# 2-D LSTM over diagonals: out gate apart from the other gates, kept products ahead of h's low half, a fifth bias matmul on short diagonals

## The chip, the cores and the metric

One core of a Trainium2 chip. The metric is the device time of one execution in microseconds (us), the median of several.

## The reference

Two layers on x of shape (4, 128, 128, 128), float32. Layer 0 is a gated long convolution with group norm and an output product. Layer 1, where the change lies, is a two-dimensional LSTM over the 128x128 grid (four images, 128 channels, 128 units):

```
proj(w, b)  = einsum('bijf,fu->ijbu', x, w) + b          # five times: f0, f1, i, o, c
f0 = sigmoid(pf0 + h_up   @ uf0)
f1 = sigmoid(pf1 + h_left @ uf1)
hsum = h_up + h_left
it = sigmoid(pi + hsum @ ui)
ot = sigmoid(po + hsum @ uo)
cp = tanh(pc + hsum @ uc)
c  = f0 * c_up + f1 * c_left + it * cp
h  = ot * tanh(c)
...
x = x + layer1(group_norm(x))
```

A cell needs the h and c of its upper and left neighbour, so the cells of one diagonal are independent and the 255 diagonals follow each other.

## The kernel before

Stages 1 and 2 (convolution, normalisation, output product) take the first 786 us of the span. Stage 3 is the recurrence. The 128 channels or units lie on the partitions, the cells of a diagonal side by side. A diagonal d has n cells for each image (n rises from 1 to 128 and falls again). While n <= 10 a step k is a whole diagonal (all four images); above that a diagonal is two steps, of two images each, and the two halves run alternately: step k needs the h of step k-2, not of step k-1. That makes 490 steps of 2n (or 4n) columns. Everything is written out by hand; each engine works through its own list in order and waits on semaphores.

One step k, by engine:

- TensorE (L985 on): four bias matmuls (f0, f1, i, o; L1005), 15 products of x (each fp32 product is three fp16 ones, `product`, L998), then the products of h. Their form depends on the next diagonal's length: up to 10 and above 92 cells the neighbours' sum `hsum` is formed on VectorE and used for i, o and c ("summed"); for 11 to 72 cells both neighbours are multiplied straight (24 matmuls: 16 with h's high half, then, after a wait for h's low half, 8 with that); for 73 to 92 cells fp32 matmuls on the sum `h_total` (L1018, L1022). `gates_done` is raised after o and after c.
- ScalarE (L1077 on): one sigmoid over f0, f1, i and o together (L1085), tanh of the candidate c with its bias as a per-partition operand (L1088), a copy `x_high` for three steps on (L1071), on some steps a normalisation of the next rows (L1066), and last, once the cell is there, tanh of the cell (L1096).
- VectorE (L1188 on): `new` = i * cand (L1130), `kept_sum` (L1124), `cell` (L1137), `x_low` (L1103), then, after ScalarE's tanh, `h_split` high (L1147 or L1159), `h_rows` (L1156), h's low half (`h_low`, L1168), `kept` of the next step = f0, f1 times the neighbours' cells (`kept_parts`, L1119, waits for the sigmoid of step k+1), and `hsum` (L1183) where it is used. With n <= 10 `kept` comes after `hsum`.
- GpSimd (POOL) writes finished rows back by DMA (L977) and, from diagonal 128 on, first clears a part of the row buffer (L965), for which `h_rows` of a block's first step waits.

The PSUM tile of a step holds five gates in six slots of 256 columns, two slots a bank: f0 f1 | i o | c. There are two such tiles, and step k's first matmul waits until ScalarE has read step k-2's.

`rounded_product(k)` is true where the next diagonal has 11 to 72 cells, `alternate(k)` where the next step is the other half.

Of the kernel before, what the change touches and what calls it, by code (L numbers as in the profile page):

```python
# [26 lines left out]
F32 = mybir.dt.float32  # L27
F16 = mybir.dt.float16
BF16 = mybir.dt.bfloat16
# [4 lines left out]
P = 128  # L34
# [20 lines left out]
NSIG = 4  # L55
# [20 lines left out]
def kept_buffers(nc, ctx):  # L76

    def sb(name, shape, dtype=F32):
        return ctx.enter_context(nc.sbuf_tensor(name, shape, dtype))

    return {
        "kernels": sb("kernels", [P, 2, K * K]),
        "tap_sum": sb("tap_sum", [P, 1]),
        "corner_conv": sb("corner_conv", [P, K, K * B]),
        "bias": sb("gate_bias", [P, NG]),
        "ps_scale": sb("ps_scale", [P, 1]),
        "w_split": sb("gate_w_split", [P, 2, 2, NG, P], F16),
        "w_bias": sb("gate_w_bias", [P, NSIG * P], BF16),
        "w_full": sb("gate_w_full", [P, NG, P]),
        "eye": sb("eye", [P, P]),  # L90
    }


def stage1(nc, keep, x_tiles, toeplitz, corner_x, corner_kernels, identity, lstm_w, lstm_b, lstm_b_row, conv_out, stats_out):
# [4 lines left out]
    with ExitStack() as ctx:  # L99
        def sb(name, shape):  # L100
            return ctx.enter_context(nc.sbuf_tensor(name, shape, F32))
# [21 lines left out]
        eye = keep["eye"]  # L123
        max_diag = sb("max_diag", [P, P])
        w_scale = sb("w_scale", [P, 1])
        bias_row = sb("gate_bias_row", [P, NSIG * P])
        bias_rest = sb("gate_bias_rest", [P, 2, NSIG * P])
        bias_bf = ctx.enter_context(nc.sbuf_tensor("gate_bias_bf", [P, 3, NSIG * P], BF16))

        conv_ps = [ctx.enter_context(nc.psum_tensor(f"conv_ps{r}", [P, B * TILES], F32)) for r in range(CONV_RING)]  # L130
        mean_ps = ctx.enter_context(nc.psum_tensor("mean_ps", [P, 512], F32))
# [633 lines left out]
MERGED = 10  # L765
DIRECT = 72
WHOLE = 92
GRID = 1.5 * 2.0 ** 13
BIAS_ROWS = 65


# [19 lines left out]
def stage3(nc, prepared, ln, x2_last, out):  # L791
# [10 lines left out]
    with ExitStack() as ctx:  # L802
# [21 lines left out]
        new = [sb(f"new{s}", [P, 2 * HW]) for s in range(2)]  # L824
        tanh_c = [sb(f"tanh_c{s}", [P, 2 * HW]) for s in range(2)]

        ps = [ctx.enter_context(nc.psum_tensor(f"gates_ps{s}", [P, NG + 1, 2 * HW], F32)) for s in range(2)]

        states_clear = sem("states_clear")
        x2_loaded = [sem(f"x2_loaded{s}") for s in range(X2_SLOTS)]  # L830
# [10 lines left out]
        sums_done = sem("sums_done")  # L841


        A_STEP, A_SIG, A_CAND, A_TANH = 3, 1, 2, 3
        C_STEP, C_KEPT, C_PAIR, C_CELL = 4, 1, 3, 4
        H_STEP, H_BOTH, H_LO = 3, 2, 3

# [8 lines left out]
        def columns(t, k):  # L856
            d, b0, b1 = steps[k]
            return t[:, 0:(b1 - b0) * diagonal(d)[1]]
# [131 lines left out]
        @block.tensor  # L990
        def _(pe):
            pe.wait_ge(states_clear, 1)
            for k, (d, b0, b1) in enumerate(steps):
                i0, n = diagonal(d)
                gate_ps = {g: packed(ps[k % 2][:, q, :], k) for q, g in enumerate(GATES)}

                def product(g, part, w_half, rhs, start=False, stop=False):
                    return pe.matmul(gate_ps[g], w_split[:, w_half, part, GATES.index(g), :], rhs,  # L998
                                     start=start, stop=stop, skip_group_check=True)

                if k >= 2:
                    pe.wait_ge(act_done, A_STEP * (k - 2) + A_CAND)
                for q, g in enumerate(GATES[:NSIG]):

                    pe.matmul(columns(ps[k % 2][:, q, :], k), w_bias[0:BIAS_ROWS, q * P:(q + 1) * P],  # L1005
                              columns(ones[0:BIAS_ROWS], k), start=(q % 2 == 0), stop=False, skip_group_check=True)
                pe.wait_ge(x_lo_ready, k + 1)
                x_hi, x_lo = x_half(k, 0), x_half(k, 1)
                for g in GATES:
                    product(g, 0, 0, x_hi, start=(g == "c"))  # L1010
                    product(g, 0, 0, x_lo)
                    product(g, 0, 1, x_hi)


                if before[k] is not None and whole(before[k]):
                    pe.wait_ge(h_done, H_STEP * (before[k] + 1))
                    for g, cells in zip(("f0", "f1"), neighbours(before[k])):
                        pe.matmul(gate_ps[g], w_full[:, GATES.index(g), :], cells,  # L1018
                                  start=False, stop=True, skip_group_check=True)
                    pe.wait_ge(sums_done, sums_through(before[k]))  # L1020
                    for g in ("i", "o", "c"):
                        done = pe.matmul(gate_ps[g], w_full[:, GATES.index(g), :], h_total[:, b0:b1, i0:i0 + n],  # L1022
                                         start=False, stop=True, skip_group_check=True)
                        if g != "i":
                            done.then_inc(gates_done, 1)
                    continue

                prev = h_split[(d + 1) % 2]
                if before[k] is not None:
                    pe.wait_ge(h_done, high_at(before[k]))  # L1030
                up, left = ([prev[:, half, b0:b1, i0 + q:i0 + q + n] for half in range(2)] for q in range(2))
                summing = before[k] is not None and summed(before[k])

                cells_of = {"f0": [up], "f1": [left], "i": [up, left], "o": [up, left], "c": [up, left]}
                direct = ("f0", "f1") if summing else ("f0", "f1", "i", "o", "c")
                for g in direct:
                    for hi, _ in cells_of[g]:
                        product(g, 1, 0, hi)
                        product(g, 1, 1, hi)
                if before[k] is not None:  # L1040
                    pe.wait_ge(h_done, H_STEP * before[k] + H_LO)
                for g in direct:
                    for _, lo in cells_of[g]:
                        done = product(g, 1, 0, lo, stop=(lo is cells_of[g][-1][1]))
                    if g in ("o", "c"):
                        done.then_inc(gates_done, 1)
                if summing:
                    pe.wait_ge(sums_done, sums_through(before[k]))
                    hi, lo = hsum[:, 0, b0:b1, i0:i0 + n], hsum[:, 1, b0:b1, i0:i0 + n]
                    for g in ("i", "o", "c"):  # L1050
                        product(g, 1, 0, hi)
                        product(g, 1, 1, hi)
                        done = product(g, 1, 0, lo, stop=True)
                        if g != "i":
                            done.then_inc(gates_done, 1)

        @block.scalar
        def _(act):
            def normalise(blk, b):

                d0, rows = blocks[blk]
                c0, c1 = span(blk)
                s = blk % X2_SLOTS
                act.wait_ge(x2_loaded[s], 16 * B * (blk // X2_SLOTS + 1))
                x = xhat[s][:, 0:rows, b, c0:c1]
                act.activation(x, x, ACT.Identity, bias=ln[:, 0, b:b + 1], scale=ln[:, 1, b:b + 1]  # L1066
                               ).then_inc(xhat_ready, 1)

            def x_high(k):
                act.wait_ge(xhat_ready, B * (steps[k][0] // ROWS + 1))  # L1070
                act.copy(x_half(k, 0), x_row(k)).then_inc(x_hi_ready, 1)  # L1071

            act.preload_act_table_set("sigmoid_and_others")
            for b in range(B):
                normalise(0, b)
            for k in range(AHEAD):
                x_high(k)  # L1077
            for k, (d, b0, b1) in enumerate(steps):
                i0, n = diagonal(d)
                s = k % 2  # L1080
                if k >= 2:
                    act.wait_ge(h_done, h_at(k - 2))
                act.wait_ge(gates_done, 2 * k + 1)
                cols = (b1 - b0) * n
                act.activation(gates[s][:, :, 0:cols], ps[s][:, 0:NSIG, 0:cols], ACT.Sigmoid,  # L1085
                               scale=ps_scale[:, 0:1]).then_inc(act_done, 1)
                act.wait_ge(gates_done, 2 * k + 2)
                act.activation(columns(cand[s], k), columns(ps[s][:, NSIG, :], k), ACT.Tanh,  # L1088
                               bias=bias[:, NSIG:NSIG + 1], scale=ps_scale[:, 0:1]).then_inc(act_done, 1)
                if k + AHEAD < len(steps):  # L1090
                    x_high(k + AHEAD)
                blk, row = divmod(d, ROWS)
                if b0 == 0 and 0 <= row - NORM_ROW < B and blk + 1 < len(blocks):
                    normalise(blk + 1, row - NORM_ROW)
                act.wait_ge(cell_done, C_STEP * k + C_CELL)
                act.activation(packed(tanh_c[s], k), cell[d % 2][:, b0:b1, 1 + i0:1 + i0 + n], ACT.Tanh  # L1096
                               ).then_inc(act_done, 1)

        @block.vector
        def _(dve):  # L1100
# [86 lines left out]
            for k, (d, _, _) in enumerate(steps):  # L1187
# [8 lines left out]
                if k + AHEAD < len(steps):  # L1196
                    x_low(k + AHEAD)
                h_and_its_high(k)
                h_low(k)

                if alternate(k) and not whole(k):
# [112 lines left out]
```

## Time and profile before

| | |
|---|---|
| time before, median of 3 runs (lowest to highest) | 2058.97 us (2056.87 to 2060.21) |
| the profiled execution | 2060.3 us, its span 2058.5 us |
| busy shares of the span: PE, PEld, DVE, ACT, POOL | 89%, 68%, 82%, 60%, 14% |
| stage 3 (first tanh of a cell to the last) | 786.8 to 2044.5 us of the span |
| mean granted TensorE clock | 0.945 of 2.4 GHz |

PE is TensorE's matmul, PEld its weight load, DVE VectorE, ACT ScalarE, SP the DMA queue's engine. In a timeline row the first number is the start, the second the duration (both us), then engine, source line, operation, output<-inputs, shapes and count (rows of equal kind are merged), and in square brackets the idle time of the engine before it with what ended it. "issue" is a wait that nothing in the profile explains. Small operations overlap: the next one starts before the recorded end of the last, so what one costs its engine is the distance between starts.

### The profile page before, as it was taken

To read this page: it belongs to the slowest core of one execution; us is meant where nothing else is said; L and a number is where in the kernel's file an instruction comes from. 1 tells how busy PE (TensorE), PEld (TensorE's weight loads), DVE (VectorE), ACT (ScalarE), POOL (GpSimd) and SP (SyncE) were. 2 spreads that over 40 slices of the span, in tenths; PEclk is the share of its full clock that TensorE was granted. 3 is DMA by queue.
4 is the path that set the end of the run, shared out by engine and by line. 5 is a ranking of instruction groups with operands and counts; after the bars stand their busy time and mean duration, and the time that the engine had idled before them with its cause. 6 is when DMAs were issued, how large, how long until landed. Compare 5 with 4: busy or idle time off the path is not lost.

```text
span 2058.5 us, 49450 instructions
## 1 busy us (share of the span) xinstructions
PE 1835.3 (89%) x20045; PEld 1404.1 (68%) x20045; DVE 1692.7 (82%) x4904; ACT 1244.6 (60%) x2441; POOL 294.7 (14%) x386
## 2 busy tenths in 40 slices
PE   6999999996756864799999999999999999999874
PEld 2444444442322324789999989988899899999773
DVE  4899988885767965788887899999999987888874
ACT  2777777666323323677776666666666667767662
POOL 3343434332111111000000000000000000000000
PEclk9999999998888985899999999999999999999985
DMA  7676676652899988755744333333322333335445
GB/s 308 263 274 263 274 269 268 251 217 89 314 388 393 383 326 225 119 107 95 121 79 75 78 81 83 83 80 78 75 57 60 68 78 75 60 71 95 76 77 110
DMA packets 214614, 333.69 MB, mean 162 GB/s; under 512 B 133744, under 2 KB 170992, under 8 KB 208240
## 3 DMA queue, kind: packets, MB, share of 16 engines
q1 hardware_dynamic: 195760, 238.51, 34.9%
q0 software_dynamic: 16896, 66.85, 17.8%
q10 hardware_dynamic: 1728, 25.17, 2.9%
q8 instruction: 157, 2.57, 0.5%
q14 instruction: 73, 0.60, 0.1%
HBM read 187.69 MB, written 133.96 MB: 156 GB/s over the span
## 4 chain that ended last, share of the span: by engine, by line
DVE 30%; PE 22%; ACT 5%; issue 3%; SPq 1%; POOL 1%; DMA 0%; DVEq 0%; ACTq 0%
PE gates_ps L998 14%; DVE kept L1119 5%; ACT tanh_c L1096 5%; DVE cell L1137 4%; DVE h_split L1168 4%; DVE h_rows L1156 4%; DVE kept_sum L1124 3%; PE gates_ps L1022 3%; DVE new L1130 3%; PE gates_ps L1018 2%; DVE hsum L1183 2%; DVE h_split L1159 2%; PE gates_ps L1005 2%; DVE h_split L1147 2%; SPq L943 1%
## 5 line engine op out<-in xcount | busy, mean ns | idle before, releaser
L998 PE MATMUL gates_ps<-x_split,gate_w_split 128*128 128x26 f16 (+48 forms) x7350 | 526.1, 222 | 9.8 <-issue 6.8
L998 PEld LDWEIGHTS gates_ps<-x_split,gate_w_split 128*128 128x128 f16 x7350 | 459.0, 98 | 13.6 <-issue 4.7
L240 PE MATMUL conv_ps<-x_in,toep 128*128 128x512 f32 x1024 | 458.5, 601 | 9.1 <-POOL x_in L219 8.3
L998 PE MATMUL gates_ps<-h_split,gate_w_split 128*128 128x22 f16 (+44 forms) x6942 | 399.2, 209 | 57.4 <-DVE h_split L1159 25.6
L998 PEld LDWEIGHTS gates_ps<-h_split,gate_w_split 128*128 128x128 f16 x6942 | 340.1, 98 | 81.9 <-DVE h_split L1147 31.6
L1085 ACT ACTIVATE gates<-gates_ps,ps_scale 128x144 f32<-128x144 f32 (+31 forms) x490 | 341.1, 696 | 73.6 <-PE gates_ps L998 49.2
L1096 ACT ACTIVATE tanh_c<-cell 128x36 f32<-128x36 f32 (+31 forms) x490 | 155.0, 316 | 359.8 <-DVE cell L1137 358.1
L240 PEld LDWEIGHTS conv_ps<-x_in,toep 128*128 128x128 f32 x1024 | 189.8, 190 | 231.2 <-issue 218.7
L1119 DVE TENSOR_TENSOR kept<-gates,cell 128x72 f32<-128x72 f32 (+31 forms) x490 | 212.3, 433 | 56.7 <-ACT gates L1085 53.9
L276 ACT ACTIVATE gate<-conv_ps 64x1024 f32<-64x1024 f32 x128 | 130.3, 1018 | 167.9 <-PE conv_ps L240 166.8
L1088 ACT ACTIVATE cand<-gates_ps,gate_bias,ps_scale 128x36 f32<-128x36 f32 (+31 forms) x490 | 222.8, 455 | 0.0
L977 POOL DMA_DIRECT2D out<-h_rows x32 | 38.9, 1215 | 1211.5 <-DVE h_rows L1156 658.1
L1005 PE MATMUL gates_ps<-ones,gate_w_bias 65*128 65x66 bf16 (+56 forms) x1960 | 198.2, 222 | 5.3 <-DVE ones L1107 5.3
L338 DVE TENSOR_TENSOR prod<-conv_ps,gate 64x1024 f32<-64x1024 f32 x128 | 156.1, 1220 | 56.7 <-ACT gate L276 53.9
L1156 DVE TENSOR_TENSOR h_rows<-gates,tanh_c 128x36 f32<-128x36 f32 (+31 forms) x490 | 145.0, 296 | 50.3 <-ACT tanh_c L1096 41.1
L219 POOL TENSOR_SCALAR x_in<-x_in,shift_scale 128x1152 f32<-128x1152 f32 x128 | 165.7, 1310 | 6.8 <-POOL shift_scale L214 6.8
L998 PE MATMUL gates_ps<-hsum,gate_w_split 128*128 128x186 f16 (+42 forms) x1449 | 153.9, 250 | 7.5 <-DVE hsum L1183 2.4
L1137 DVE TENSOR_TENSOR cell<-kept_sum,new 128x36 f32<-128x36 f32 (+31 forms) x490 | 146.2, 298 | 16.8
L1071 ACT CAST x_split<-xhat 128x36 f16<-128x36 f32 (+31 forms) x490 | 146.6, 300 | 0.0
L1005 PEld LDWEIGHTS gates_ps<-ones,gate_w_bias 65*128 65x128 bf16 x1960 | 138.7, 98 | 10.4 <-DVE ones L1107 5.4
L1103 DVE TENSOR_TENSOR x_split<-xhat,x_split 128x36 f16<-128x36 f32 (+31 forms) x490 | 142.8, 292 | 3.1 <-ACT x_split L1071 3.1
L1124 DVE TENSOR_TENSOR kept_sum<-kept 128x36 f32<-128x36 f32 (+31 forms) x490 | 143.2, 292 | 0.7
(118 smaller groups left out, 2147.5 us busy)
## 6 DMA issues: line engine op xcount, KB each, us to landing
x_in<-x_tiles SPq DMA_DIRECT2D x32, 2312.0 KB, 8.7
out<-h_rows POOLq DMA_DIRECT2D x31, 2048.0 KB, 14.2
conv_scratch<-soft SPq DMA_DIRECT2D x32, 1024.0 KB, 5.2
h_in<-conv_scratch SPq DMA_DIRECT2D x64, 512.0 KB, 5.4
xr_in<-x_res SPq DMA_DIRECT2D x64, 512.0 KB, 6.5
toep<-toeplitz SPq DMA_DIRECT2D x32, 512.0 KB, 9.7
out<-skewed ACTq DMA_DIRECT2D x8, 2048.0 KB, 17.5
out<-skewed_last ACTq DMA_DIRECT2D x4, 2048.0 KB, 17.6
```

The lines of the kernel that those rows point to most:

```text
L219: op = pool.tensor_scalar(xs, xs, shift_scale[s][:, 0, b:b + 1], shift_scale[s][:, 1, b:b + 1], ALU.add, ALU.mult)
L240: mm = pe.matmul(conv_ps[m % CONV_RING][:, bb * TILES:(bb + 2) * TILES], toep[g % SLOTS][:, c, right, :], rhs, start=(right == 0), stop=(r ...
L338: dve.tensor_tensor(prod[g % 2][main, c // 2], conv_ps[m % CONV_RING][main], gate[c // 2][main], ALU.mult).then_inc(prod_done, 1)
L998: return pe.matmul(gate_ps[g], w_split[:, w_half, part, GATES.index(g), :], rhs, start=start, stop=stop, skip_group_check=True)
L1005: pe.matmul(columns(ps[k % 2][:, q, :], k), w_bias[0:BIAS_ROWS, q * P:(q + 1) * P], columns(ones[0:BIAS_ROWS], k), start=(q % 2 == 0), sto ...
L1085: act.activation(gates[s][:, :, 0:cols], ps[s][:, 0:NSIG, 0:cols], ACT.Sigmoid, scale=ps_scale[:, 0:1]).then_inc(act_done, 1)
L1088: act.activation(columns(cand[s], k), columns(ps[s][:, NSIG, :], k), ACT.Tanh, bias=bias[:, NSIG:NSIG + 1], scale=ps_scale[:, 0:1]).then_i ...
L1096: act.activation(packed(tanh_c[s], k), cell[d % 2][:, b0:b1, 1 + i0:1 + i0 + n], ACT.Tanh).then_inc(act_done, 1)
L1119: dve.tensor_tensor(packed(kept[k % 2], k), packed(gates[k % 2][:, 0:2], k), up_left, ALU.mult).then_inc(cell_done, 1)
L1124: dve.tensor_tensor(columns(kept_sum[k % 2], k), columns(kept[k % 2][:, 0], k), columns(kept[k % 2][:, 1], k), ALU.add).then_inc(cell_done, 1)
L1137: dve.tensor_tensor(cell[d % 2][:, b0:b1, 1 + i0:1 + i0 + n], packed(kept_sum[k % 2], k), packed(new[k % 2], k), ALU.add).then_inc(cell_do ...
L1156: dve.tensor_tensor(h_here(k), o, t, ALU.mult).then_inc(h_done, H_STEP if whole(k) else 1)
```

## The change

ScalarE's sigmoid is split: f0, f1 and i first, then tanh of the candidate, then the sigmoid of o as an instruction of its own. TensorE finishes i, c, o in this order and raises `gates_done` after each of the three. The PSUM tile gets eight slots (four banks), with f0 f1 | i | c | o each in its own bank where ScalarE reads apart. On steps with 11 to 72 cells on the next diagonal, VectorE does `kept_parts(k + 1)` before `h_low(k)` instead of after it. On diagonals of up to 40 cells the candidate's bias comes by a fifth bias matmul, and the tanh takes no bias operand; the bias tables of stage 1 grow from 512 to 640 columns for that.

```diff
+NARROW = 40
+PS_SLOT = {"f0": 0, "f1": 1, "i": 2, "c": 4, "o": 6}
...
-        ps = [ctx.enter_context(nc.psum_tensor(f"gates_ps{s}", [P, NG + 1, 2 * HW], F32)) for s in range(2)]
+        ps = [ctx.enter_context(nc.psum_tensor(f"gates_ps{s}", [P, 8, 2 * HW], F32)) for s in range(2)]
...
-        A_STEP, A_SIG, A_CAND, A_TANH = 3, 1, 2, 3
+        G_STEP, G_SIG, G_CAND, G_OUT = 3, 1, 2, 3
+        A_STEP, A_SIG, A_CAND, A_OUT, A_TANH = 4, 1, 2, 3, 4
...
                 if k >= 2:
-                    pe.wait_ge(act_done, A_STEP * (k - 2) + A_CAND)
-                for q, g in enumerate(GATES[:NSIG]):
-
-                    pe.matmul(columns(ps[k % 2][:, q, :], k), w_bias[0:BIAS_ROWS, q * P:(q + 1) * P],
-                              columns(ones[0:BIAS_ROWS], k), start=(q % 2 == 0), stop=False, skip_group_check=True)
+                    pe.wait_ge(act_done, A_STEP * (k - 2) + A_OUT)
+                by_matmul = GATES if n <= NARROW else GATES[:NSIG]
+                for q, g in enumerate(by_matmul):
+
+                    pe.matmul(columns(ps[k % 2][:, PS_SLOT[g], :], k), w_bias[0:BIAS_ROWS, q * P:(q + 1) * P],
+                              columns(ones[0:BIAS_ROWS], k), start=(g != "f1"), stop=False, skip_group_check=True)
...
-                direct = ("f0", "f1") if summing else ("f0", "f1", "i", "o", "c")
+                direct = ("f0", "f1") if summing else ("f0", "f1", "i", "c", "o")
...
-                    if g in ("o", "c"):
+                    if g not in ("f0", "f1"):
                         done.then_inc(gates_done, 1)
...
-                act.wait_ge(gates_done, 2 * k + 1)
+                act.wait_ge(gates_done, G_STEP * k + G_SIG)
                 cols = (b1 - b0) * n
-                act.activation(gates[s][:, :, 0:cols], ps[s][:, 0:NSIG, 0:cols], ACT.Sigmoid,
+                act.activation(gates[s][:, 0:3, 0:cols], ps[s][:, 0:3, 0:cols], ACT.Sigmoid,
                                scale=ps_scale[:, 0:1]).then_inc(act_done, 1)
-                act.wait_ge(gates_done, 2 * k + 2)
-                act.activation(columns(cand[s], k), columns(ps[s][:, NSIG, :], k), ACT.Tanh,
-                               bias=bias[:, NSIG:NSIG + 1], scale=ps_scale[:, 0:1]).then_inc(act_done, 1)
+                act.wait_ge(gates_done, G_STEP * k + G_CAND)
+                if n <= NARROW:
+                    act.activation(columns(cand[s], k), columns(ps[s][:, PS_SLOT["c"], :], k), ACT.Tanh,
+                                   scale=ps_scale[:, 0:1]).then_inc(act_done, 1)
+                else:
+                    act.activation(columns(cand[s], k), columns(ps[s][:, PS_SLOT["c"], :], k), ACT.Tanh,
+                                   bias=bias[:, NSIG:NSIG + 1], scale=ps_scale[:, 0:1]).then_inc(act_done, 1)
+                act.wait_ge(gates_done, G_STEP * k + G_OUT)
+                act.activation(columns(gates[s][:, 3], k), columns(ps[s][:, PS_SLOT["o"], :], k), ACT.Sigmoid,
+                               scale=ps_scale[:, 0:1]).then_inc(act_done, 1)
...
                 h_and_its_high(k)
+                if rounded_product(k) and alternate(k):
+                    kept_parts(k + 1)
+                    h_low(k)
+                    continue
                 h_low(k)
```

On VectorE, at the turn from 30 to 31 cells, before (`h_split<-gates` is h's high half, `h_split<-h_rows` its low half, `kept` the products of the next step):

```order
L1147 TENSOR_TENSOR h_split<-gates,tanh_c 128x2x30 [waits act_done]
L1156 TENSOR_TENSOR h_rows<-gates,tanh_c 128x2x30
L1168 TENSOR_TENSOR h_split<-h_rows,h_split 128x2x30 [waits h_done]
L1119 TENSOR_TENSOR kept<-gates,cell 128x2x62 [waits act_done]
L1130 TENSOR_TENSOR new<-gates,cand 128x62 [waits act_done]
```

and now:

```order
L1154 TENSOR_TENSOR h_split<-gates,tanh_c 128x2x30 [waits act_done]
L1163 TENSOR_TENSOR h_rows<-gates,tanh_c 128x2x30
L1126 TENSOR_TENSOR kept<-gates,cell 128x2x62 [waits act_done]
L1175 TENSOR_TENSOR h_split<-h_rows,h_split 128x2x30 [waits h_done]
L1137 TENSOR_TENSOR new<-gates,cand 128x62 [waits act_done]
```

The `kept` operation, which waits for ScalarE's sigmoid, now stands between `h_rows` and the low half, which waits for `h_rows`.

On ScalarE, one step of 31 cells, before:

```order
L1085 ACTIVATE gates<-gates_ps,ps_scale 128x4x62 [waits gates_done,h_done]
L1088 ACTIVATE cand<-gates_ps,gate_bias,ps_scale 128x62 [waits gates_done]
L1071 CAST x_split<-xhat 128x2x33 [waits xhat_ready]
L1096 ACTIVATE tanh_c<-cell 128x62 [waits cell_done]
```

and now:

```order
L1085 ACTIVATE gates<-gates_ps,ps_scale 128x3x62 [waits gates_done,h_done]
L1089 ACTIVATE cand<-gates_ps,ps_scale 128x62 [waits gates_done]
L1095 ACTIVATE gates<-gates_ps,ps_scale 128x62 [waits gates_done]
L1071 CAST x_split<-xhat 128x2x33 [waits xhat_ready]
L1103 ACTIVATE tanh_c<-cell 128x62 [waits cell_done]
```

The first sigmoid has three gates in place of four, the candidate reads no `gate_bias`, and the out gate's sigmoid is a fourth instruction ahead of the copy.

## Rows read from the trace of the kernel before

**Rows 1.** Busy time by stretch: start:end and length, engines' busy (instructions), clock, DMA.

```profile
core 0: us, PE busy (x) PEld busy (x) DVE busy (x) ACT busy (x) POOL busy (x), PEclk, DMA share, GB/s
...
816.00:918.40 102.40, 87.20 (x2588) 81.01 (x2585) 80.35 (x481) 67.35 (x255) 4.49 (x4) 0.87 0.65 116
918.40:960.70 42.30, 42.21 (x938) 40.39 (x935) 36.89 (x175) 31.26 (x95) 1.53 (x2) 1.00 0.70 130
960.70:1061.10 100.40, 100.40 (x1784) 100.37 (x1782) 86.60 (x337) 69.30 (x178) 3.59 (x3) 1.00 0.50 88
1061.10:1174.20 113.10, 113.10 (x1176) 111.32 (x1175) 90.15 (x285) 80.19 (x172) 2.41 (x2) 1.00 0.46 89
1174.20:1660.40 486.20, 478.81 (x4814) 435.15 (x4813) 449.35 (x1276) 314.92 (x603) 14.06 (x14) 1.00 0.35 73
...
1914.60:2020.00 105.40, 84.11 (x2542) 77.42 (x2539) 80.36 (x483) 65.42 (x257) 7.83 (x8) 0.86 0.51 87
```

**Rows 2.** Timeline of VectorE at 31 and 32 cells.

```profile
885.36 0.22 DVE L1147 TENSOR_TENSOR h_split<-gates,tanh_c 128x62 f16<-128x62 f32 x1 [0.18 <-ACT tanh_c L1096]
885.50 0.22 DVE L1156 TENSOR_TENSOR h_rows<-gates,tanh_c 128x62 f32<-128x62 f32 x1
885.75 0.22 DVE L1168 TENSOR_TENSOR h_split<-h_rows,h_split 128x62 f16<-128x62 f32 x1
885.89 0.28 DVE L1119 TENSOR_TENSOR kept<-gates,cell 128x128 f32<-128x128 f32 x1
886.10 0.22 DVE L1130 TENSOR_TENSOR new<-gates,cand 128x64 f32<-128x64 f32 x1
...
887.03 0.23 DVE L1147 TENSOR_TENSOR h_split<-gates,tanh_c 128x64 f16<-128x64 f32 x1 [0.18 <-ACT tanh_c L1096]
```

**Rows 3.** Timeline of ScalarE over the same step.

```profile
885.07 0.26 ACT L1096 ACTIVATE tanh_c<-cell 128x62 f32<-128x62 f32 x1 [0.62 <-DVE cell L1137]
885.23 0.46 ACT L1085 ACTIVATE gates<-gates_ps,ps_scale 128x256 f32<-128x256 f32 x1
885.59 0.40 ACT L1088 ACTIVATE cand<-gates_ps,gate_bias,ps_scale 128x64 f32<-128x64 f32 x1
...
886.74 0.26 ACT L1096 ACTIVATE tanh_c<-cell 128x64 f32<-128x64 f32 x1 [0.62 <-DVE cell L1137]
```

**Rows 4.** Timeline of TensorE's weight loads over the same step.

```profile
885.63 0.78 PEld L998 LDWEIGHTS gates_ps<-h_split,gate_w_split 128*128 128x128 f16 x24 [0.31 <-DVE h_split L1147]
...
886.47 0.54 PEld L998 LDWEIGHTS gates_ps<-x_split,gate_w_split 128*128 128x128 f16 x15
887.31 0.18 PEld L998 LDWEIGHTS gates_ps<-h_split,gate_w_split 128*128 128x128 f16 x4 [0.31 <-DVE h_split L1147]
```

**Rows 5.** Timeline of a merged step (7 cells, four images), weight loads and ScalarE.

```profile
801.09 0.32 PEld L998 LDWEIGHTS gates_ps<-hsum,gate_w_split 128*128 128x128 f16 x9
...
801.33 0.18 PEld L1005 LDWEIGHTS gates_ps<-ones,gate_w_bias 65*128 65x128 bf16 x4
...
801.53 0.35 ACT L1085 ACTIVATE gates<-gates_ps,ps_scale 128x112 f32<-128x112 f32 x1 [1.40 <-PE gates_ps L998]
```

**Rows 6.** Waits at 11 to 40 cells: total us, times, longest; 816-918.4, then 1914.6-2020.

```profile
PE gates_ps L998 <- issue: 7.7, 5, 2.4
...
PE gates_ps L998 <- issue: 6.7, 6, 2.1
...
DVE h_rows L1156 <- POOL h_rows L965: 3.8, 4, 1.3
```

**Rows 7.** Timeline at 112 and 113 cells, ScalarE's sigmoid and VectorE's `kept`.

```profile
1302.53 1.00 ACT L1085 ACTIVATE gates<-gates_ps,ps_scale 128x904 f32<-128x904 f32 x1
...
1303.70 0.62 DVE L1119 TENSOR_TENSOR kept<-gates,cell 128x452 f32<-128x452 f32 x1
```

**Rows 8.** Timeline of ScalarE at 52 cells, a step with a normalisation.

```profile
960.23 0.82 ACT L1066 ACTIVATE xhat<-xhat,ln 128x512 f32<-128x512 f32 x1
...
961.10 0.29 ACT L1096 ACTIVATE tanh_c<-cell 128x104 f32<-128x104 f32 x1
```

More of the change, by code:

```diff
@@ L87, in kept_buffers @@
         "w_split": sb("gate_w_split", [P, 2, 2, NG, P], F16),
-        "w_bias": sb("gate_w_bias", [P, NSIG * P], BF16),
+        "w_bias": sb("gate_w_bias", [P, NG * P], BF16),
         "w_full": sb("gate_w_full", [P, NG, P]),
@@ L125, in stage1 @@
         w_scale = sb("w_scale", [P, 1])
-        bias_row = sb("gate_bias_row", [P, NSIG * P])
-        bias_rest = sb("gate_bias_rest", [P, 2, NSIG * P])
-        bias_bf = ctx.enter_context(nc.sbuf_tensor("gate_bias_bf", [P, 3, NSIG * P], BF16))
+        bias_row = sb("gate_bias_row", [P, NG * P])
+        bias_rest = sb("gate_bias_rest", [P, 2, NG * P])
+        bias_bf = ctx.enter_context(nc.sbuf_tensor("gate_bias_bf", [P, 3, NG * P], BF16))
         conv_ps = [ctx.enter_context(nc.psum_tensor(f"conv_ps{r}", [P, B * TILES], F32)) for r in range(CONV_RING)]
@@ L994, in _ @@
                 i0, n = diagonal(d)
-                gate_ps = {g: packed(ps[k % 2][:, q, :], k) for q, g in enumerate(GATES)}
+                gate_ps = {g: packed(ps[k % 2][:, q, :], k) for g, q in PS_SLOT.items()}
                 def product(g, part, w_half, rhs, start=False, stop=False):
@@ L1001, in _ @@
                 if k >= 2:
-                    pe.wait_ge(act_done, A_STEP * (k - 2) + A_CAND)
-                for q, g in enumerate(GATES[:NSIG]):
-                    pe.matmul(columns(ps[k % 2][:, q, :], k), w_bias[0:BIAS_ROWS, q * P:(q + 1) * P],
-                              columns(ones[0:BIAS_ROWS], k), start=(q % 2 == 0), stop=False, skip_group_check=True)
+                    pe.wait_ge(act_done, A_STEP * (k - 2) + A_OUT)
[3 more added lines that the diff above has]
+                              columns(ones[0:BIAS_ROWS], k), start=(g != "f1"), stop=False, skip_group_check=True)
                 pe.wait_ge(x_lo_ready, k + 1)
                 x_hi, x_lo = x_half(k, 0), x_half(k, 1)
-                for g in GATES:
-                    product(g, 0, 0, x_hi, start=(g == "c"))
+                for g in PS_SLOT:
+                    product(g, 0, 0, x_hi, start=(g not in by_matmul))
                     product(g, 0, 0, x_lo)
@@ L1020, in _ @@
                     pe.wait_ge(sums_done, sums_through(before[k]))
[L1021 to L1025, printed above, removed]
+                    for g in ("i", "c", "o"):
+                        pe.matmul(gate_ps[g], w_full[:, GATES.index(g), :], h_total[:, b0:b1, i0:i0 + n],
+                                  start=False, stop=True, skip_group_check=True).then_inc(gates_done, 1)
                     continue
@@ L1049, in _ @@
                     hi, lo = hsum[:, 0, b0:b1, i0:i0 + n], hsum[:, 1, b0:b1, i0:i0 + n]
-                    for g in ("i", "o", "c"):
+                    for g in ("i", "c", "o"):
                         product(g, 1, 0, hi)
                         product(g, 1, 1, hi)
-                        done = product(g, 1, 0, lo, stop=True)
-                        if g != "i":
-                            done.then_inc(gates_done, 1)
+                        product(g, 1, 0, lo, stop=True).then_inc(gates_done, 1)
         @block.scalar
@@ L1303 @@
         "lstm_b": np.stack([a[c1 + "b" + g] for g in GATES], 1),
-        "lstm_b_row": np.stack([a[c1 + "b" + g] for g in GATES[:NSIG]]).reshape(-1),
+        "lstm_b_row": np.stack([a[c1 + "b" + g] for g in GATES]).reshape(-1),
     }
```

## The prediction

> **What bounds the kernel now.** The busy shares of the whole span (PE 89%, DVE 82%) name no single bound, so I read stage 3 by stretches that follow the length of a diagonal, and in each the timeline of one step, to see who waits last. The rising half is in [rows 1]; the falling half mirrors it.
>
> 11 to 40 cells, 816 to 918 us, 60 steps: weight loads are busy 81.0 of 102.4 us, VectorE 80.4. Neither is full, so a loop across engines sets the pace. It shows at 31 cells. ScalarE's tanh of the cell starts at 885.07 and the next one at 886.74, a period of 1.67 [rows 3]. On VectorE the high half starts 0.03 after that tanh ends, then `h_rows` after 0.14, the low half after 0.25 (it waits for `h_rows` to be written), `kept` after 0.14, `new` after 0.21 [rows 2]; sum, cell and the next tanh follow. VectorE's list and one tanh make the loop. TensorE waits in it: 0.31 idle before h's products [rows 4]. So does ScalarE: 0.62 before each tanh.
>
> 41 to 51 cells: weight loads 40.4 of 42.3 us. The same loop, but TensorE's spare time runs out. 51 to 72 cells: 100.37 of 100.40, and 73 to 92: 111.3 of 113.1 with PE busy throughout; TensorE is the bound. 93 to 128 cells and back, 486 us: VectorE busy 449.4, its list and the tanh are the loop again, but there `kept` starts at 1303.70, though the sigmoid had ended at 1303.53 [rows 7]: it waits for VectorE's earlier work, not for ScalarE. With up to 10 cells the whole chain is serial: the sigmoid sat idle 1.40 for TensorE [rows 5].
>
> **The change, part by part.**
>
> *Low half behind `kept`, 11 to 40 cells.* Now `h_rows` starts at 885.50 and `kept` could follow 0.14 later, at 885.64. It needs the sigmoid, which starts at 885.23 behind the tanh (TensorE has finished before) and lasts 0.46 for 256 columns. 64 columns less are worth 0.05: 904 columns take 1.00 and 256 take 0.46, so 0.8 ns each [rows 3, 7]. It ends at 885.64, and with the 0.03 from one engine to the other `kept` starts at 885.67. The low half follows after 0.21, at 885.88, its input long ready; `new` after 0.14, at 886.02 against 886.10. Saved: 0.08 to 0.09, I take 0.09. Bounds: 0.11 (all of the low half's wait, 0.25 less 0.14) and 0.04 (if a sigmoid with three gates is no shorter than with four).
>
> Who could take that back? `new` needs the candidate. Its start moves with the shorter sigmoid from 885.59 to 885.54; with its bias operand it lasts 0.40 and is ready at 885.97, before 886.02. So the bias-free tanh buys nothing on the path, whatever it saves: the price without the operand isn't in the trace, the nearest row being the sigmoid of [rows 3] less its extra columns, 0.46 - 192 x 0.0008 = 0.31. If it is no cheaper, still nothing is lost. The out gate's sigmoid costs the same 0.31, some 0.2 from start to start, and hides in the 0.62 before the tanh. Behind it are queued the copy, the normalisation and that tanh. TensorE's first matmul of step k+2 now waits for it too, but it ends by 886.15 (885.54 + 0.30 + 0.31) and that matmul comes at 886.35, after the 24 of h.
>
> The low half is now ready at 885.88 + 0.22 + 0.03 = 886.13. TensorE wants it after 16 matmuls of 0.03 (23 intervals in 0.78 less one load of 0.10) from 885.63, at 886.11 [rows 4]. A wait of 0.02, and behind it 0.31 of spare time.
>
> The fifth bias matmul adds 0.03 to TensorE, again within 0.31. At 1.2 GHz there is no such room: 43 matmuls of 44 columns need 1.58 us, the whole period. The granted clock was 0.87 and 0.86 in the two stretches [rows 1], so a quarter of each ran at the lower level; I count some 12 steps there with more than 17 cells, which gain nothing and pay 0.03. Four more steps are held by GpSimd's clearing (3.8 us, 4 times [rows 6]), which runs from the previous step's `h_rows` and takes what it takes: the wait there grows by what the step gained. Leaves 120 - 12 - 4 = 104 steps x 0.09 = 9.4, less 0.4.
>
> *41 to 50 cells, 40 steps.* The same 0.08 of VectorE's time, but not more than TensorE can spare. Its idle time in [rows 1] is 1.9 us in 22 steps, a mean of 0.09; falling evenly to nothing at 51 cells, it is about 0.18 at 41. Up to 46 cells 24 x 0.08 = 1.9; the last 16 steps at a mean of 0.045 give 0.7. Together 2.6.
>
> *Up to 10 cells, 19 steps that wait.* Here the order counts: i is done three matmuls before o, 3 x 0.027 (9 loads from 801.09 to 801.33), and 28 columns less save 0.02. Together 0.10 on a serial chain: 1.9 us.
>
> *Elsewhere nothing.* 51 to 92 cells: TensorE has as many matmuls as before. 93 cells and more: VectorE's list is unchanged, and an earlier sigmoid is no use to a `kept` that doesn't wait for it. The extra sigmoid lies in ScalarE's idle time (busy 315 of 486). If that cover were gone, 142 steps x 0.2 would cost 28 us; there is 1.2 us a step of it. The wider bias tables add 128 columns to a few operations in stage 1, under 1 us on an engine that isn't its bound.
>
> *Normalisations.* On one step in four of the rising half ScalarE normalises before the tanh. At 52 cells that ended at 961.05 for a tanh at 961.10 [rows 8]. The out gate pushes it by 0.2, the shorter sigmoid pulls 0.05 to 0.09 back, so it ends after the tanh's new time. I charge 15 steps x 0.04 and 5 x 0.10: 1.1.
>
> *TensorE's unexplained stalls.* h's products waited 7.7 and 6.7 us in 11 "issue" waits at 11 to 40 cells [rows 6], and nowhere in the wider stretches. They come where its instructions go by fastest. With 88 instructions for 86 a step, and a pace 6% faster, I charge 8% of 14.4: 1.2.
>
> The Trainium skill (Runtime: NRT & Kernel Launch, Instruction fetch mechanics) says fetching instructions is hidden behind the sequencer's own issue time, except after a branch. By that rule more matmuls bring no more stalls and the sum would be 1.2 us better.
>
> Sum: 9.4 - 0.4 + 2.6 + 1.9 - 1.1 - 1.2 = 11.2 us. The profiled execution took 2060.3 (span 2058.5 and 1.8 around it), 1.3 above the median. It would take 2049.1; against the median that is 2047.8, rounded 2048.
>
> **Rivals.**
>
> 1. *The gain is less than half* (2051 to 2055, chance 0.15): the sigmoid isn't shorter (0.04 for 0.09, 104 x 0.05 = 5.2 lost: 2053), or the low half reaches TensorE late. For: it comes within 0.02 of being waited for. Against: TensorE issues i's last matmul near 886.25, and ScalarE can't take it before 886.8.
> 2. *A larger gain* (2036 to 2041, 0.10): the full 0.11 (2.1 more), no charge for normalisations and stalls (2.3), and stalls that happen to fall away, half of 14.4.
> 3. *Slower* (2062, 0.06): the "issue" stalls more than double. Place: TensorE at 11 to 40 cells; they average 1.3 us, and the only stretches with them besides the merged steps are those where the granted clock is below 1. 14.4 more on top of the sum give 2047.8 + 14.4 = 2062. It decides from 11 us of further stalls (15 to be told from no change); for it speaks only that they exist and that the engine runs closer to them.
> 4. *No change* (2055 to 2063, 0.08 beside that): the saved 0.09 reappears as a wait for the candidate or tanh, leaving the merged steps and 41 to 50 cells partly: 1.9 + 1 - 2.7 = 0, 2059. That needs the candidate 0.09 later than its row says.
>
> **How the numbers follow.** The forecast (2041 to 2051) has 0.61, the rivals 0.15, 0.10, 0.06 and 0.08. The range 2040 to 2055 leaves out about half of rival 2 and rivals 3 and 4, some 0.19. About 0.2% (4 us) is what a measurement of this kernel can tell from no change. Faster (below 2054.9): 0.61 + 0.15 + 0.10 = 0.86; slower 0.05; the same 0.09.
>
> **What the profile would show.** Right: at 31 cells a period near 1.58 and `kept` 0.17 after `h_rows`; at 51 cells and more periods as before; merged steps 0.10 shorter; candidates of about 0.31 at 64 columns. Wrong: VectorE waiting for ScalarE between `h_rows` and `kept` by more than 0.05, TensorE waiting for the low half (`h_split` L1175), longer steps above 92 cells, or more than 20 us of "issue" waits.

## The result: 5.7 us faster, half of the forecast gain

| | before | changed |
|---|---|---|
| median (lowest to highest), 7 runs each | 2058.97 us (2056.87 to 2061.26) | 2053.32 us (2049.04 to 2055.28) |
| ratio, 95% interval | | 0.9968 [0.9958, 0.9977] |
| span of the profiled execution | 2058.5 us | 2051.5 us |
| first tanh of a cell to the last | 786.8 to 2044.5 | 790.1 to 2037.4 |
| busy PE, PEld, DVE, ACT | 89, 68, 82, 60% | 89, 69, 82, 64% |

2048 was forecast, with 2040 to 2055. The measured 2053.32 lies in that range, but in the part that the prediction had given to its first rival (2051 to 2055). In the profiled executions the recurrence took 1257.7 us before and 1247.3 now, 10.4 less against a forecast of 11.2. But it began 3.3 us later, so the span fell by only 7.0.

The stretches of the changed kernel, columns as in [rows 1]. The first is the merged steps (up to 10 cells), the next five are 11 to 40, 41 to 50, 51 to 72, 73 to 92 and 93 cells to 128 and back, the last is the falling half from 40 to 11 cells. (In [rows 1] the stretch up to 960.7 us also holds the diagonal of 51 cells, with which the fourth begins here, so those two rows do not compare as they stand.)

```profile
790.10:818.60 28.50, 14.80 (x385) 12.69 (x386) 14.96 (x90) 11.97 (x56) 1.45 (x1) 0.50 0.96 328
818.60:920.20 101.60, 86.92 (x2649) 82.35 (x2646) 76.03 (x481) 70.20 (x316) 4.42 (x4) 0.87 0.64 118
920.20:957.80 37.60, 37.58 (x863) 36.70 (x860) 32.96 (x161) 30.71 (x106) 1.60 (x2) 1.00 0.65 125
957.80:1061.30 103.50, 103.50 (x1858) 103.47 (x1855) 86.70 (x351) 79.04 (x231) 3.60 (x3) 1.00 0.52 93
1061.30:1174.80 113.50, 113.50 (x1179) 111.82 (x1179) 89.89 (x285) 86.21 (x213) 2.41 (x2) 1.00 0.45 88
1174.80:1661.00 486.20, 478.91 (x4816) 435.29 (x4815) 449.32 (x1275) 336.49 (x746) 14.07 (x14) 1.00 0.34 73
...
1912.90:2013.80 100.90, 85.21 (x2605) 79.41 (x2601) 75.69 (x483) 69.19 (x317) 7.84 (x8) 0.87 0.52 92
```

Above 72 cells nothing moved by more than 0.4 us, with 486.2 us for the longest diagonals in both. Most of the gain lies at 40 to 11 cells on the way down (105.4 to 100.9) and at 41 to 50 cells (first tanh to first tanh 38.7 to 37.7 on the way up, 39.2 to 37.7 down). On the way up, 11 to 40 cells took 102.4 and now 101.6, though the steps there shortened by as much as on the way down. VectorE at 31 and 32 cells, against [rows 2]:

```profile
887.59 0.22 DVE L1154 TENSOR_TENSOR h_split<-gates,tanh_c 128x62 f16<-128x62 f32 x1 [0.18 <-ACT tanh_c L1103]
887.73 0.22 DVE L1163 TENSOR_TENSOR h_rows<-gates,tanh_c 128x62 f32<-128x62 f32 x1
887.90 0.29 DVE L1126 TENSOR_TENSOR kept<-gates,cell 128x128 f32<-128x128 f32 x1
888.11 0.22 DVE L1175 TENSOR_TENSOR h_split<-h_rows,h_split 128x62 f16<-128x62 f32 x1
888.24 0.22 DVE L1137 TENSOR_TENSOR new<-gates,cand 128x64 f32<-128x64 f32 x1
...
889.18 0.23 DVE L1154 TENSOR_TENSOR h_split<-gates,tanh_c 128x64 f16<-128x64 f32 x1 [0.18 <-ACT tanh_c L1103]
```

`kept` 0.17 after `h_rows`, low half 0.21 later, `new` 0.13 after that, and 1.59 from one high half to the next for 1.67: each as worked out. ScalarE over the same step, against [rows 3]:

```profile
887.30 0.26 ACT L1103 ACTIVATE tanh_c<-cell 128x62 f32<-128x62 f32 x1 [0.47 <-DVE cell L1144]
887.46 0.40 ACT L1085 ACTIVATE gates<-gates_ps,ps_scale 128x192 f32<-128x192 f32 x1
887.77 0.31 ACT L1089 ACTIVATE cand<-gates_ps,ps_scale 128x64 f32<-128x64 f32 x1
887.96 0.32 ACT L1095 ACTIVATE gates<-gates_ps,ps_scale 128x64 f32<-128x64 f32 x1
...
888.89 0.26 ACT L1103 ACTIVATE tanh_c<-cell 128x64 f32<-128x64 f32 x1 [0.47 <-DVE cell L1144]
```

The sigmoid over three gates lasts 0.40 for 0.46, the candidate 0.31 for 0.40, the out gate 0.32, and there is still 0.47 of idle time before the tanh. A merged step of 7 cells, against [rows 5]; i is ready earlier and the sigmoid starts 0.36 after hsum's first load, for 0.44:

```profile
803.97 0.32 PEld L1001 LDWEIGHTS gates_ps<-hsum,gate_w_split 128*128 128x128 f16 x9
...
804.33 0.33 ACT L1085 ACTIVATE gates<-gates_ps,ps_scale 128x84 f32<-128x84 f32 x1 [1.31 <-PE gates_ps L1001]
```

TensorE's waits at 11 to 40 cells, up and then down, against [rows 6]:

```profile
PE gates_ps L1001 <- issue: 11.9, 8, 2.3
PE gates_ps L1009 <- issue: 0.6, 1, 0.6
...
PE gates_ps L1001 <- issue: 6.7, 5, 2.0
```

19.2 us in 14 waits, for 14.4 in 11.

So two things were open: whether the 3.3 us ahead of the recurrence are chance or the wider bias tables, and whether the stalls belong to the change. A third was which of the three parts earns the gain.

### The profile page after: what moved, and what is told of

It reads as the page before. It is cut to its first block, busy times and chain, and to the rows that moved or that the text cites. A ratio compares the mean times of both kernels' runs of the same rounds, so it can differ in the third digit from the quotient of the medians.

```text
span 2051.5 us, 50220 instructions
## 1 busy us (share of the span) xinstructions
PE 1834.8 (89%) x20185; PEld 1408.3 (69%) x20185; DVE 1676.0 (82%) x4904; ACT 1302.8 (64%) x2931; POOL 295.5 (14%) x386
## 4 chain that ended last, share of the span: by engine, by line
PE 27%; DVE 25%; ACT 5%; issue 2%; SPq 1%; POOL 0%; DMA 0%; DVEq 0%
PE gates_ps L1001 19%; DVE kept L1126 5%; ACT tanh_c L1103 4%; DVE cell L1144 4%; DVE h_rows L1163 3%; PE gates_ps L1026 3%; DVE h_split L1175 3%; DVE kept_sum L1131 3%; PE gates_ps L1009 3%; DVE new L1137 3%; PE gates_ps L1022 2%; DVE hsum L1190 2%; DVE h_split L1166 2%; SPq L946 1%; DVE h_split L1154 1%
## 5 line engine op out<-in xcount | busy, mean ns | idle before, releaser
L1085 ACT ACTIVATE gates<-gates_ps,ps_scale 128x108 f32<-128x108 f32 (+31 forms) x490 | 287.0, 586 | 77.2 <-PE gates_ps L1001 49.8
L1009 PE MATMUL gates_ps<-ones,gate_w_bias 65*128 65x28 bf16 (+62 forms) x2100 | 202.0, 219 | 5.9 <-DVE ones L1114 5.3
L1095 ACT ACTIVATE gates<-gates_ps,ps_scale 128x36 f32<-128x36 f32 (+31 forms) x490 | 182.3, 372 | 0.0
L1092 ACT ACTIVATE cand<-gates_ps,gate_bias,ps_scale 128x82 f32<-128x82 f32 (+29 forms) x350 | 169.7, 485 | 0.0
L1071 ACT CAST x_split<-xhat 128x36 f16<-128x36 f32 (+31 forms) x490 | 151.1, 309 | 0.0
## 6 DMA issues: line engine op xcount, KB each, us to landing
out<-skewed ACTq DMA_DIRECT2D x8, 2048.0 KB, 17.9
```

The source lines that it names most:

```text
L1009: pe.matmul(columns(ps[k % 2][:, PS_SLOT[g], :], k), w_bias[0:BIAS_ROWS, q * P:(q + 1) * P], columns(ones[0:BIAS_ROWS], k), start=(g != "f ...
L1085: act.activation(gates[s][:, 0:3, 0:cols], ps[s][:, 0:3, 0:cols], ACT.Sigmoid, scale=ps_scale[:, 0:1]).then_inc(act_done, 1)
L1092: act.activation(columns(cand[s], k), columns(ps[s][:, PS_SLOT["c"], :], k), ACT.Tanh, bias=bias[:, NSIG:NSIG + 1], scale=ps_scale[:, 0:1] ...
L1095: act.activation(columns(gates[s][:, 3], k), columns(ps[s][:, PS_SLOT["o"], :], k), ACT.Sigmoid, scale=ps_scale[:, 0:1]).then_inc(act_done, 1)
```

## The experiments

**The changed kernel again**, the same source.

> The changed kernel once more. Its first profile gave back 10.4 us in the recurrence and lost 3.3 us before it, 786.8 to 790.1 us to the first tanh of a cell. Theory A (the 3.3 us are chance between executions): this profile reaches that tanh within 2 us of 787 and the time is 2049 to 2051. Theory B (the wider bias tables cost the stages before): again 789 to 791 and 2053. Either: steps of 31 cells at 1.58 us, merged steps 0.10 shorter; waits called issue at 11 to 40 cells anywhere from 14 to 20 us (14.4 before, 18.6 or more in the first profile).

2052.28 us, ratio 0.9964 [0.9951, 0.9978]. (Every ratio is against the kernel before as measured in the same series: a median of 2059.56 us for this experiment and the next three, 2060.0 for the last four.) First tanh at 789.0, recurrence 1247.1 us. In the waits, 13.1 and 6.8 us of "issue". The shape repeats: late start, short recurrence, more stalls.

**Without the third part.**

```diff
-NARROW = 40
+NARROW = 0
...
-        "w_bias": sb("gate_w_bias", [P, NG * P], BF16),
+        "w_bias": sb("gate_w_bias", [P, NSIG * P], BF16),
```

and the other bias tables at 512 columns likewise.

> The changed kernel without its third part: the candidate's bias is an operand of the tanh everywhere, there is no fifth bias matmul, and the bias tables are 512 columns as before. By my sum the fifth matmul buys nothing on the path (new starts after the candidate either way), costs 0.4 us at the lower clock and a share of 1.2 us of stalls: steps of 31 cells stay at 1.58, time 0 to 2 us better than the changed kernel. If the wider tables cost 3 us in the stages before, 3 to 5 us better. Rival: the candidate without its bias operand is what shortened the steps; then 31 cells take 1.61 or more and the time is 3 us or more worse.

2051.55 us, 0.9961 [0.9949, 0.9974]; against the changed kernel the difference (1 us) is within the spread. Steps of 31 cells stay at 1.58. At 11 to 16 cells, though, they are 0.03 to 0.05 longer, which I had excluded, and still 0.02 at 17; from 22 cells on the full-clock steps are equal. Here at 13 cells, VectorE and ScalarE without the third part:

```profile
2000.91 0.19 DVE L1154 TENSOR_TENSOR h_split<-gates,tanh_c 128x26 f16<-128x26 f32 x1 [0.20 <-ACT tanh_c L1103]
...
2001.25 0.18 DVE L1175 TENSOR_TENSOR h_split<-h_rows,h_split 128x26 f16<-128x26 f32 x1
2001.39 0.19 DVE L1137 TENSOR_TENSOR new<-gates,cand 128x26 f32<-128x26 f32 x1
```

```profile
2000.99 0.36 ACT L1092 ACTIVATE cand<-gates_ps,gate_bias,ps_scale 128x26 f32<-128x26 f32 x1
```

The candidate ends at 2001.35 and `new` starts at 2001.39, 0.14 after the low half, where `kept_sum` follows `new` after 0.10. In the changed kernel at 14 cells `new` follows the low half after 0.10. So the operand matters only where all else is short. First tanh 787.6; stalls 10.4 and 7.5 us. The recurrence took 1248.0 us for 1247.3: the third part gains little there and its tables lose more before it.

**The tables alone.** The kernel before with 640 columns in the bias tables.

```diff
-        "w_bias": sb("gate_w_bias", [P, NSIG * P], BF16),
+        "w_bias": sb("gate_w_bias", [P, NG * P], BF16),
```

> The kernel before, with nothing but the bias tables of stage 1 widened from 512 to 640 columns (the fifth part is never used). Theory A (chance): ratio 1.000, first tanh at 786 to 788. Theory B (the tables cost): 3 us slower, ratio 1.0015, first tanh near 790.

2061.67 us, 1.001 [1.0001, 1.0019]: about 2 us slower where 3 were expected, with the recurrence at 1257.9 as before. Stage 1 of this kernel on VectorE, at the place of the tables:

```profile
405.41 1.23 DVE L338 TENSOR_TENSOR prod<-conv_ps,gate 64x1024 f32<-64x1024 f32 x1
406.67 1.61 DVE L409 TENSOR_SCALAR gate_bias_row<-gate_bias_row,w_scale 128x640 f32<-128x640 f32 x1
...
411.62 0.98 DVE L417 COPY gate_w_bias<-gate_bias_bf 1x640 bf16<-1x640 bf16 x3
412.63 1.22 DVE L338 TENSOR_TENSOR prod<-conv_ps,gate 64x1024 f32<-64x1024 f32 x1
...
414.34 0.16 DVE L323 TENSOR_TENSOR ssq<-dev,mv 128x4 f32<-128x4 f32 x1
```

and the same in the kernel before:

```profile
405.62 1.23 DVE L338 TENSOR_TENSOR prod<-conv_ps,gate 64x1024 f32<-64x1024 f32 x1
406.88 1.53 DVE L409 TENSOR_SCALAR gate_bias_row<-gate_bias_row,w_scale 128x512 f32<-128x512 f32 x1
...
411.28 0.88 DVE L417 COPY gate_w_bias<-gate_bias_bf 1x512 bf16<-1x512 bf16 x3
412.19 1.22 DVE L338 TENSOR_TENSOR prod<-conv_ps,gate 64x1024 f32<-64x1024 f32 x1
...
413.90 0.16 DVE L323 TENSOR_TENSOR ssq<-dev,mv 128x4 f32<-128x4 f32 x1
```

Between the two `prod` lie 7.22 us for 6.57. What TensorE waits for there is not `prod` but `ssq` (squares for the group norm) behind it in VectorE's list. TensorE's wait in the window from 400 to 420 us, the kernel before, then tables alone:

```profile
PE ssq_ps L231 <- DVE ssq L323: 2.2, 1, 2.2
...
PE ssq_ps L231 <- DVE ssq L323: 2.9, 1, 2.9
```

So the 0.65 us on VectorE came through as 0.7 us on TensorE, which was waiting at that place already (2.2 us in all four traces with 512 columns, 2.9 in four of the five with 640 in one block; the fifth, the changed kernel's first, came to the place late and waited 1.8). The loss became larger than that. The convolution's matmuls between 380 and 440 us, the kernel before, tables alone, and the last experiment below (columns: PE, PEld, clock, DMA):

```profile
380.00:440.00 60.00, 53.89 (x123) 22.19 (x121) 1.00 0.63 248
```

```profile
380.00:440.00 60.00, 53.80 (x118) 22.36 (x118) 0.97 0.62 247
```

```profile
380.00:440.00 60.00, 55.63 (x126) 23.17 (x127) 1.00 0.65 252
```

Five matmuls fewer in the same 60 us, at 0.47 each (1024 in 475 us) 2.3 us, and a mean granted clock of 0.97: after the longer wait TensorE ran for a while at 1.2 GHz, which it did not before.

The first tanh of a cell is a rough measure of this, since later stages scatter too: it came at 785.9 to 787.9 in the four traces with 512 columns and at 787.1 to 790.1 in the five with 640 in one block. Stage 1 alone is sharp. From its first `prod` to its last lie 471.4 to 471.6 us in the four and 473.3 to 473.5 in the five, 1.9 us more, and the lower clock behind that wait stands in all five and in none of the four. Of the 3.3 us by which the first profile began late, some 1.4 are therefore chance.

**The order alone.** The kernel before with `kept` moved ahead of the low half.

```diff
                 h_and_its_high(k)
+                if rounded_product(k) and alternate(k):
+                    kept_parts(k + 1)
+                    h_low(k)
+                    continue
                 h_low(k)
```

> The kernel before, with kept ahead of the low half and nothing else: one sigmoid over four gates. At 31 cells that sigmoid ends at 885.69, so kept at 885.72, the low half 0.21 and new 0.14 later, 886.07 against 886.10: 0.03 to 0.04 saved for 0.09 in the changed kernel, about 0.01 at 50 cells; 104 steps give 3 to 4 us, time 2055 to 2056. Rival (the shorter sigmoid is worth nothing, the order is everything): 0.09 a step and 9 us or more. Other rival (kept waits for the sigmoid longer than its price says, and the low half behind it is late for TensorE): no gain or a loss.

2055.95 us, 0.9986 [0.9977, 0.9994]. VectorE at 31 cells:

```profile
882.98 0.22 DVE L1156 TENSOR_TENSOR h_rows<-gates,tanh_c 128x62 f32<-128x62 f32 x1
883.20 0.29 DVE L1119 TENSOR_TENSOR kept<-gates,cell 128x128 f32<-128x128 f32 x1
...
884.48 0.23 DVE L1147 TENSOR_TENSOR h_split<-gates,tanh_c 128x64 f16<-128x64 f32 x1 [0.18 <-ACT tanh_c L1096]
```

`kept` comes 0.22 after `h_rows`, held by the sigmoid over four gates: 0.05 more than in the changed kernel, and the step is 0.03 shorter than before, not 0.09. At 50 to 54 cells steps are up to 0.02 longer than before, where 0.01 shorter was expected.

**The out gate alone.** The kernel without the third part and also without the move: the four lines above taken out again.

> The kernel before with the out gate apart, i, c, o in this order and four banks, and nothing else: low half ahead of kept as before, no fifth matmul, tables of 512 columns. In the kernel before kept at 31 cells starts 0.17 after the sigmoid's end, held by the low half, so an earlier sigmoid gives nothing there: steps of 31 cells stay at 1.67. Merged steps 0.10 shorter, 1.7 to 1.9 us in all: time 2057 to 2058. Rival (the sigmoid, not the order, carries the gain): 31 cells at 1.60 or less and 2052. With the order alone worth 3.6 us and this 2, the two together (7 to 8) are then more than their sum.

2058.5 us, 0.9993 [0.9984, 1.0002], for 2057 to 2058 expected: the medians differ by 1.5, the interval includes no change. Its steps of 31 cells:

```profile
885.72 0.22 DVE L1163 TENSOR_TENSOR h_rows<-gates,tanh_c 128x62 f32<-128x62 f32 x1
885.97 0.22 DVE L1175 TENSOR_TENSOR h_split<-h_rows,h_split 128x62 f16<-128x62 f32 x1
886.11 0.28 DVE L1126 TENSOR_TENSOR kept<-gates,cell 128x128 f32<-128x128 f32 x1
...
887.25 0.23 DVE L1154 TENSOR_TENSOR h_split<-gates,tanh_c 128x64 f16<-128x64 f32 x1 [0.18 <-ACT tanh_c L1103]
```

1.67 from high half to high half, as before. A sigmoid ready sooner is no use while `kept` stands behind the low half; the merged steps alone gained 1.3 us. Order alone 3.6, gate alone 1.5, both 8.0 (the kernel without the third part). By medians the surplus of 2.9 us over the sum is within the spread of the three ratios taken together; what shows it are the steps at 31 cells, 0.03 and nothing alone and 0.09 together.

**Three more matmuls** on the short diagonals.

```diff
+                for _ in range(3 if n <= NARROW else 0):
+                    pe.matmul(columns(ps[k % 2][:, PS_SLOT["c"], :], k), w_bias[0:BIAS_ROWS, 4 * P:5 * P],
+                              columns(ones[0:BIAS_ROWS], k), start=True, stop=False, skip_group_check=True)
```

> The changed kernel with three more bias matmuls a step on diagonals of up to 40 cells; each starts the candidate's sum anew, so the result stays the same. Full-clock steps have room for 0.09 at 31 cells (they stay at 1.58) and are 0.01 to 0.02 longer at 40; at the lower clock some 12 steps pay 0.11. That is 1.5 to 2 us without any more stalls. Theory A (fetch is hidden, stalls don't go with the number of matmuls): 2054, issue waits 19 to 20 us as in the two profiles of the changed kernel. Theory B (TensorE is short of instructions on short diagonals): 6 of 94 instructions more, issue waits 23 us or more, time 2056 or more.

2063.41 us, 1.0017 [1.0007, 1.0027]; 10 to 11 us above the changed kernel, and the recurrence 1258.3 us for 1247.3. Full-clock steps are the same (1.57 at 31 cells). Up and down, the waits:

```profile
PE gates_ps L1001 <- issue: 11.8, 8, 2.7
PE gates_ps L1009 <- issue: 4.1, 2, 2.9
PE gates_ps L1012 <- issue: 3.2, 1, 3.2
...
PE gates_ps L1001 <- issue: 6.3, 6, 2.4
```

25.4 us, 6 more than in the changed kernel, and on the way up 109.8 us for 101.6 (mean granted clock 0.86 for 0.87 there). Theory A is out. Theory B's sign came, but 6 us of waits and the 1.5 to 2 that were priced leave some 3 of the 11 us that no run here splits further. The stalls by kernel: 14.4 before, 16.1 order alone, 14.5 gate alone, 17.9 both, 19.2 and 19.9 with the fifth matmul, 25.4 with three more. The tables alone, with the steps of before, gave 15.5, so 1 us is chance.

What these waits end with stands in the same traces, in the records of the DMA queues. The page counts one queue of kind "instruction" by packets and MB, here in the kernel before and in this one:

```profile
q8 instruction: 157, 2.57, 0.5%
...
q8 instruction: 161, 2.64, 0.5%
```

Its packets have 16 KB each; for the 40090 and 41210 weight loads and matmuls of the two kernels that is about 64 bytes apiece, so it brings TensorE's instructions. In the recurrence the ten traces hold 118 "issue" waits of TensorE over 0.4 us. Every one of them ended 1.2 to 1.9 us (median 1.4) after such a packet had landed, and the packet before that had come 4.4 to 12.2 us earlier. Chance would not put all 118 there: TensorE waited for its next instructions.

**The fifth matmul on every diagonal**, `NARROW = 128`.

> The changed kernel with the fifth bias matmul on all diagonals. Where TensorE is the bound nothing covers it: 88 steps of 51 to 72 cells at 0.045 to 0.06 (some 4.5 us), 80 steps of 73 to 92 at 0.06 to 0.08 (5.5 us). Above 92 cells TensorE waits 0.15 to 0.38 a step for hsum and the matmul takes 0.08 to 0.11: hidden. At 41 to 50 it eats the rest of the spare time, 0.5 us. So 10.5 us on the changed kernel, 2063, slower than before. Rival (the candidate's bias operand held ScalarE on the long diagonals, and without it they shorten): 2055 or less.

2065.76 us, 1.0025 [1.0015, 1.0036], some 3 us above the 2063 expected. 73 to 92 cells, then 93 to 128 and back:

```profile
1064.60:1180.80 116.20, 116.20 (x1217) 114.52 (x1216) 90.16 (x285) 82.56 (x212) 2.41 (x2) 1.00 0.45 86
1180.80:1667.00 486.20, 484.17 (x4959) 451.80 (x4957) 449.33 (x1275) 325.22 (x746) 14.07 (x14) 1.00 0.34 73
```

From 51 to 92 cells, up and down, the four stretches lost 2.7, 2.8, 3.0 and 2.2 us against the changed kernel, 10.7 for some 10. At 11 to 40 cells, where this kernel and the changed one are the same, it took another 2 us longer, which is chance. On the longest diagonals 143 more matmuls (16.5 us of weight loads) cost nothing. TensorE is the bound in the first of the two stretches shown and waits in the second.

**Tables spread out, fifth matmul up to 16 cells**, drawn from the above.

```diff
-NARROW = 40
+NARROW = 16
...
                 elif g == W_MAX_GROUP + 6:
                     split_bias()
+                elif g == W_MAX_GROUP + 7:
+                    split_bias_rest()
+                elif g == W_MAX_GROUP + 8:
+                    place_bias()
```

> The changed kernel with two edits: the fifth matmul only up to 16 cells, where the profile without it shows new waiting for the candidate (steps 0.03 to 0.05 longer), and the preparation of the bias tables spread over three groups of stage 1 in place of one. The six traces show stage 1 1.9 us longer with 640 columns at just that group, so this is to win back 2 us and perhaps 1 more; the stalls are to be those without the fifth matmul, 18 us for 19.5. Time 2048.5 to 2050, ratio 0.995. Rival (several small holds of VectorE cost stage 1 as much as one long one): 2051 to 2052.

2048.21 us, 0.994 [0.9928, 0.9953], the fastest kernel here; its interval lies below that of the changed kernel's first series and just overlaps that of the second, and its median is 4 to 5 us under the changed kernel's two medians. The convolution did 126 matmuls in the 60 us above, three more than before: the old tables had cost something too. From the first `prod` to the last it took 469.7 us, 3.7 less than the changed kernel, and between 400 and 420 us TensorE no longer waited for `ssq`. First tanh at 784.8. The stalls, 18.8 us for 18 expected, stayed.

## Why the prediction held, and where it missed

The range held partly by luck. Losses of some 6 us that the sum had left out or priced too low (tables 2, stalls 4) were made up in part by 2.4 us of gains that it had left out as well; without these the time would have been some 2055.7, outside the range (an estimate from the terms below). The measured time is in the first rival's range (2051 to 2055), without either of that rival's causes: the sigmoid was shorter, and on ordinary steps TensorE did not wait for the low half.

*The shortened steps, 9.4 us:* right in mechanism and size at 31 cells, and the order alone gave 0.03 for its lower bound of 0.04 (a sigmoid no shorter). At 11 to 16 cells the saving was 0.12 to 0.14 and not 0.09; my one worked step was too wide to stand for these.

*The candidate "buys nothing on the path":* wrong at 11 to 17 cells, by 0.02 to 0.05 a step. Checked at 31 cells, where it had 0.05 to spare, it was taken for all.

*41 to 50 cells, 2.6 us:* 2.5 came, and 1.4 more at 51 to 72 cells, 0.9 of it at 51 to 54, where I had TensorE as the bound. Weight loads without a gap do not show that the engine can go no faster; at 52 cells steps of 2.05 became 1.97. The limit lies near 55 cells.

*Merged steps 1.9:* 1.6. *Elsewhere nothing:* confirmed above 72 cells, and with its cover taken away by the fifth matmul everywhere. *Clearing by GpSimd:* three of the four steps kept their length within 0.05, as said; the one at 15 cells took 3.03 for 2.92. *Normalisations:* these steps at 41 to 50 cells lost their whole 0.08 or a little more, as charged.

*The wider tables, "under 1 us on an engine that isn't its bound":* the step that failed. It was named and left out of the sum; it measured 2 us. The operations sit in one block ahead of an `ssq` for which TensorE waits, and a busy share below 100% is not cover at that place.

*The stalls, 1.2 us:* the other mis-sized term, 5 measured. They grow out of proportion to pace and instruction count, and with 19.2 and 19.9 us they stayed just under the 20 that the prediction had named as a sign of being wrong. The Trainium skill (Runtime: NRT & Kernel Launch, Instruction fetch mechanics) says that without a branch fetch stays hidden. These traces do not agree: three more matmuls raised the stalls from 19.2 to 25.4 us, and all 118 waits ended just behind a packet of instructions. Why most of them fall on the rising half (12.5 of 19.2 us) stays open.

The sum with the measured sizes (11.2 - 2 - 4 + 1.4 + about 1 at the narrow steps) is 7.6, against 5.7 to 7.3 measured in the two series.

## What to carry to other kernels

Two edits that each free one engine's turn can be worth little alone and more together: look for what holds the operation next once the first hold is gone. Work out such a step at both ends of the range of sizes, not in the middle. And price one-off preparations at their place in an engine's list, by who waits for the operations behind them, not by the engine's share.

## What the runs showed of the hardware that I had not expected

A hold of 0.65 us on VectorE cost the convolution 1.9 us: 0.7 as a longer wait of TensorE, the rest together with a lower granted clock behind it (0.97 for 1.00 over the 60 us). At 11 to 40 cells TensorE outran the delivery of its own instructions: the waits that end with a 16 KB packet of them grew from 14.4 to 25.4 us as its matmuls a step went from 43 to 47 and steps from 1.67 to 1.58 us at 31 cells. An operand for the bias costs a tanh 0.09 us (0.40 for 0.31 at 64 columns).
